# Layer-1 output projection: weight loads, the order of the query products, and the place of the second batch's product

### What is the reference?

```python
def _L1_xattn_ref(query, key, value, Wq, Wk, Wv, Wo):
    ...
    probs = jax.nn.softmax(scores, axis=-1)
    out = jnp.einsum('bhqk,bhkd->bhqd', probs, v)
    out = out.transpose(0, 2, 1, 3).reshape(b, sq, DIM)
    return out @ Wo

def _L1_ffn_ref(x, sign, scale):
    ...
    s = jax.nn.softplus(scale)
    return jnp.einsum('bsi,io->bso', x, sign) * s

x = x + _L1_xattn_ref(_layernorm(x, axis=-1), ctx_4096, ctx_4096, ...)
x = x + _L1_ffn_ref(_layernorm(x, axis=-1), L1_ffn_sign, L1_ffn_scale)
```

### Which lines change?

The loads of the output weights, of the stored attention outputs of batches 0 and 1 and of the sign weights are issued at the end of the turn that makes the last queries, and that turn makes the query products in steps 2 and 3 in place of 2 to 5. In the last heads turn the output weights are split from step 0 on, the product of batch 0 runs in steps 3 to 9, and that of batch 1 in steps 8 and 9, into a PSUM tile that takes the place of the two query banks. The last block opens with the product of batch 2, for which GpSimd's split of batch 2 comes ahead of the normalisation of batch 0; batch 3's attention output is loaded and split earlier.

```diff
--- before.py
+++ after.py
@@ -40,9 +40,10 @@
 KVD = KV1 * D1
 UQ = UH + BOT
 MASKED = 1e30
-WO_HIGH_AT = {3: (0,), 4: (1,), 5: (2,), 6: (3,), 7: (4, 5), 8: (6, 7)}
-WO_LOW_AT = {4: (0,), 5: (1,), 6: (2,), 7: (3,), 8: (4, 5), 9: (6, 7)}
-WO_USED_AT = {6: (0,), 7: (1,), 8: (2, 3), 9: (4, 5, 6, 7)}
+WO_HIGH_AT = {0: (0,), 1: (1,), 2: (2,), 3: (3,), 4: (4,), 5: (5,), 6: (6,), 7: (7,)}
+WO_LOW_AT = {1: (0,), 2: (1,), 3: (2,), 4: (3,), 5: (4,), 6: (5,), 7: (6,), 8: (7,)}
+WO_USED_AGAIN_AT = {8: (0, 1, 2, 3), 9: (4, 5, 6, 7)}
+WO_USED_AT = {3: (0,), 4: (1,), 5: (2,), 6: (3,), 7: (4, 5), 8: (6,), 9: (7,)}
 FFN_KEPT = 44 * 1024 // 4
 NORM_SHIFT = 256.0
 LN_EXP, EXP_TANH = "natural_log_exp_and_others", "exp_and_others"
@@ -1414,7 +1415,8 @@
         score_bank = [ctx.enter_context(nc.psum_tensor(f"b_score{i}", [P, HALF], F32)) for i in range(2)]
         turn_bank = ctx.enter_context(nc.psum_tensor("b_turn", [P, HALF], F32))
         out_bank = ctx.enter_context(nc.psum_tensor("b_out", [P, HALF], F32))
-        q_bank = [ctx.enter_context(nc.psum_tensor(f"b_q{i}", [P, HALF], F32)) for i in range(2)]
+        f.second_out = ctx.enter_context(nc.psum_tensor("b_q_wide", [P, DM], F32))
+        q_bank = [f.second_out[:, i * HALF:(i + 1) * HALF] for i in range(2)]
         wide = f.wide
         GCOL = REP * P
         NG = KV1
@@ -1517,10 +1519,20 @@
                 sems.zero_before(nc)
 
             def turn(eng, before, i, qk, ffn, first):
-                if i is not None and i.index == OWN - 1:
-
-                    need(sp, q_ready, i, 2)
-                    need(sp, x2_made, i, 1)
+                if first is not None and first.index > 1:
+                    load_x1(first)
+                if before is not None:
+                    if qk is not None:
+                        load_kv(qk)
+                    need(sp, o_copied, before, 2)
+                    sp.dma_start(o_dram[before.index], o_sb[before.odd][:, :, :].rearrange("p a b -> p (a b)")).then_inc(o_out.sems[before.odd], 16)
+                if ffn is not None:
+                    need(sp, x2_made, ffn, 1)
+                    sp.dma_start(x2_dram[ffn.index], x2[ffn.odd][:, :]).then_inc(x2_out.sems[ffn.odd], 16)
+                if qk is not None and qk.index == OWN - 1:
+
+                    need(sp, q_ready, qk, 2)
+                    need(sp, x2_made, qk, 1)
                     for n in range(KT // 2):
                         if n == 2:
                             for b in range(2):
@@ -1528,19 +1540,8 @@
                                 sp.dma_start(f.out_raw[b][:, :, :].rearrange("p t c -> p (t c)"),
                                              o_dram[b]).then_inc(next_loaded[0], 16)
                         sp.dma_start(next_raw[0][:, 2 * n:2 * n + 2], w["L1_xattn_Wo"][:, 2 * n:2 * n + 2]).then_inc(s_raw[n], 16)
-                if first is not None and first.index > 1:
-                    load_x1(first)
-                if before is not None:
-                    if qk is not None:
-                        load_kv(qk)
-                    need(sp, o_copied, before, 2)
-                    sp.dma_start(o_dram[before.index], o_sb[before.odd][:, :, :].rearrange("p a b -> p (a b)")).then_inc(o_out.sems[before.odd], 16)
-                if i is not None and i.index == OWN - 1:
                     for n in range(0, KT, 2):
                         sp.dma_start(next_raw[1][:, n:n + 2], w["L1_ffn_sign"][:, n:n + 2]).then_inc(next_loaded[1], 16)
-                if ffn is not None:
-                    need(sp, x2_made, ffn, 1)
-                    sp.dma_start(x2_dram[ffn.index], x2[ffn.odd][:, :]).then_inc(x2_out.sems[ffn.odd], 16)
 
             schedule(start, turn)(sp)
             f.x2_out, f.o_out = x2_out, o_out
@@ -1580,7 +1581,7 @@
                         pr = prob[:, g % 4].rearrange("p (r k) -> p r k", r=REP)
                         nc.gpsimd.tensor_tensor(pr, pr, s_inv[g % 2][:, :].unsqueeze(2).to_broadcast([P, REP, P]),
                                                 ALU.mult).then_inc(s_normed.sem, 1)
-                        if i.index == OWN - 1 and g in (3, 7):
+                        if i.index == OWN - 1 and g in (1, 5):
                             low_out(g // 4)
                 if first is not None:
                     add_h(first)
@@ -1674,15 +1675,17 @@
                                           probT[c][:, :], start=True, stop=True, tile_position=(0, c * D1))
                 mm.then_inc(o_ready.sem, 1)
 
-            def project_out(t):
+            def project_out(b, t):
                 if t == 0:
                     need(pe, x2_made, Batch(OWN - 1), 1)
-                    pe.wait_ge(f.uq_low_made, 3)
+                    pe.wait_ge(f.uq_low_made, 3 + b)
+                    if b == 1:
+                        need(pe, qT_low, Batch(OWN - 1), 2)
                 pe.wait_ge(s_wq_low, KT + t + 1)
                 for half in range(2):
                     cols = slice(half * HALF, (half + 1) * HALF)
-                    product(nc, wide[:, cols], [m[:, t] for m in f.out_hl[0]], [f.wo_hi[:, t, cols], wq[0][:, t, cols]],
-                            t == 0, t == KT - 1)
+                    product(nc, (wide, f.second_out)[b][:, cols], [m[:, t] for m in f.out_hl[b]],
+                            [f.wo_hi[:, t, cols], wq[0][:, t, cols]], t == 0, t == KT - 1)
 
             def start(eng, i):
                 pass
@@ -1716,7 +1719,11 @@
                         if s == 0:
                             turn_h2(qk)
                         elif 2 <= s <= 5:
-                            make_q(qk, (s - 2) // 2, s % 2)
+                            if qk.index < OWN - 1:
+                                make_q(qk, (s - 2) // 2, s % 2)
+                            elif s < 4:
+                                make_q(qk, s - 2, 0)
+                                make_q(qk, s - 2, 1)
                             if s == 4:
                                 turn_k(qk, 0)
                         elif s == 8:
@@ -1727,7 +1734,9 @@
                         weigh_values(before, i, 1)
                     if i is not None and i.index == OWN - 1:
                         for n in WO_USED_AT.get(s, ()):
-                            project_out(n)
+                            project_out(0, n)
+                        for n in WO_USED_AGAIN_AT.get(s, ()):
+                            project_out(1, n)
                     if first is not None and first.index > 1 and s == STEPS - 1:
                         turn_h(first)
 
@@ -1848,7 +1857,7 @@
                     if i is not None and i.index == OWN - 1:
                         for n in WO_HIGH_AT.get(s, ()):
                             high_wo(n)
-                        if s in (2, 6):
+                        if s in (1, 5):
                             high_out(s // 4)
                     if ffn is not None and ffn.index > 0:
                         if s == 0:
@@ -2057,7 +2066,7 @@
             return ctx.enter_context(nc.psum_tensor(f"c_{name}", [P, DM], F32))
 
         wide_bank("wide_kept")
-        o_wide, t_wide, s_wide = (f.wide, wide_bank("o_wide")), wide_bank("t_wide"), wide_bank("s_wide")
+        o_wide, s_wide, t_wide = (f.wide, f.second_out), wide_bank("s_wide"), wide_bank("t_wide")
         kept = sb("kept", [P, FFN_KEPT + DM])
         sb("ident_kept", [P, P])
         ident = f.ident
@@ -2111,18 +2120,17 @@
             def load_o(i):
 
                 need(sp, f.o_out, i, 1)
-                need(sp, o_ready, i.before(3), 1)
                 sp.dma_start(o_raw[i.odd][:, :, :].rearrange("p t c -> p (t c)"), o_dram[i.index]).then_inc(o_in.sems[i.odd], 16)
 
             load_x2(Batch(0))
             load_o(Batch(2))
             load_x2(Batch(1))
+            load_o(Batch(3))
             sp.dma_start(soft[:, 0:1], w["L1_ffn_scale"].partition_broadcast(P)).then_inc(s_scale, 16)
 
             def fill(eng, i):
                 load_x2(Batch(2))
                 load_x2(Batch(3))
-                load_o(Batch(3))
 
             def step(eng, i, nxt):
                 for half in range(2):
@@ -2157,12 +2165,12 @@
                 nc.gpsimd.tensor_tensor(ln[:, 3:4], ln[:, 2:3], ln[:, 1:2], ALU.mult).then_inc(ln_rs.sem, 1)
 
             def fill(eng, i):
-                pass
+                split_o(Batch(2))
 
             def step(eng, i, nxt):
                 norm(i)
-                if i.index < 2:
-                    split_o(i.after().after())
+                if i.index == 0:
+                    split_o(Batch(3))
 
             schedule(fill, step)(pool)
 
@@ -2199,18 +2207,16 @@
                 mm.then_inc(f_ready.sem, 1)
 
             def fill(eng, i):
-                out_proj(Batch(1), 0)
-                out_proj(Batch(1), 1)
+                out_proj(Batch(2), 0)
+                out_proj(Batch(2), 1)
                 turn_h(Batch(0))
-                out_proj(Batch(2), 0)
 
             def step(eng, i, nxt):
                 sign_proj(i, 0)
```

(11 more changed lines are left out.)

### Where does the old version spend its time?

The page is one execution under the profiler, slowest core; times in us unless marked ns, Lnnn a source line. Parts: engine busy times, 40 slices in busy tenths (PEclk is TensorE's granted clock), DMA queues, the critical chain, the costliest instruction groups (busy, mean ns, idle before and its releaser), DMA issues. The chain is left out here.

```text
span 1285.8 us, 18456 instructions; the slowest of 8 cores (1277.0 to 1285.8 us)
## 1 busy us (share of the span) xinstructions
PE 1214.9 (94%) x5802; PEld 892.7 (69%) x5802; DVE 1121.6 (87%) x1547; ACT 1043.6 (81%) x1865; POOL 947.9 (74%) x736
## 2 busy tenths in 40 slices
PE   4899999999999999999999999999988889987898
PEld 2577777777777777777777777777657666665687
DVE  5999999999999999999999999999878577867522
ACT  4699999999999999999999999999896456777411
POOL 3589999999998999999998899999886233225210
PEclk9999999999999999999999999999998799998999
DMA  5876666555655455465655555555744210027301
GB/s 152 163 159 132 139 145 159 126 133 135 130 123 126 115 128 135 115 133 127 139 127 131 115 116 140 123 121 117 174 125 141 91 56 18 25 92 260 115 25 41
DMA packets 166756, 156.50 MB, mean 122 GB/s; under 512 B 11906, under 2 KB 145860, under 8 KB 165380
## 3 DMA queue, kind: packets, MB, share of 16 engines
q1 hardware_dynamic: 166660, 155.33, 49.7%
HBM read 78.74 MB, written 9.44 MB: 69 GB/s over the span
## 5 line engine op out<-in xcount | busy, mean ns | idle before, releaser
L764 POOL TENSOR_TENSOR a_q_T_lo<-a_q_T_raw,a_q_T_hi 128x512 fp32r<-128x512 f32 x256 | 329.9, 1300 | 8.8 <-ACT a_q_T_raw L1110 7.7
L756 POOL TENSOR_TENSOR a_q_sm<-a_q_sm,a_q_inv 128x1024 f32<-128x1024 f32 x128 | 243.9, 1905 | 75.9 <-DVE a_q_inv L1337 75.8
L842 PE MATMUL a_qT_and_c<-a_k_expT,a_ctxT 128*128 128x512 f32 x512 | 261.3, 592 | 0.9 <-issue 0.9
L850 PEld LDWEIGHTS a_qT_and_c<-a_ident,a_q_sm 128*128 128x128 f32 x1024 | 126.5, 140 | 118.4 <-issue 95.4
L1109 ACT CAST a_q_T_hi<-a_qT_and_c 128x512 fp32r<-128x512 f32 x256 | 155.7, 608 | 40.9 <-PE a_qT_and_c L850 40.9
L1308 DVE TENSOR_REDUCE a_k_neg<-a_k_bank 128x1 f32<-128x1024 f32 x126 | 151.1, 1199 | 11.1 <-PE a_k_bank L97 8.7
L850 PE MATMUL a_qT_and_c<-a_ident,a_q_sm 128*128 128x128 f32 x1024 | 153.8, 273 | 6.9 <-ACT a_q_T_raw L1110 4.9
L1095 ACT ACTIVATE a_k_exp<-a_k_bank,a_k_neg 128x1024 f32<-128x1024 f32 x126 | 143.0, 1135 | 20.3 <-DVE a_k_neg L1308 20.1
L1325 DVE TENSOR_TENSOR a_q_sm<-a_q_wide,a_q_neg 128x1024 f32<-128x1024 f32 x128 | 156.4, 1222 | 3.0 <-PE a_qT_and_c L850 0.6
L1110 ACT COPY a_q_T_raw<-a_qT_and_c 128x512 f32<-128x512 f32 x256 | 158.5, 619 | 0.0
L1319 DVE TENSOR_REDUCE a_q_neg<-a_q_wide 128x16 f32<-128x1024 f32 x128 | 152.0, 1187 | 5.3 <-PE a_q_wide L97 5.1
(11 more groups left out here) (295 smaller groups left out, 2894.7 us busy)
## 6 DMA issues: line engine op xcount, KB each, us to landing
a_k_expT<-a_k_blocks SPq DMA_DIRECT2D x512, 128.0 KB, 3.3
a_ctx_raw<-in_ctx_dram SPq DMA_DIRECT2D x32, 512.0 KB, 4.7
a_x<-in_x_dram SPq DMA_DIRECT2D x32, 512.0 KB, 3.8
a_ctxT<-in_ctx_T_dram SPq DMA_DIRECT2D x32, 512.0 KB, 3.3
wq_raw<-in_L_xattn_Wq_dram SPq DMA_DIRECT2D x8, 512.0 KB, 7.2
wo_raw<-in_L_xattn_Wo_dram SPq DMA_DIRECT2D x4, 1024.0 KB, 11.5
sign_raw<-in_L_ffn_sign_dram SPq DMA_DIRECT2D x4, 1024.0 KB, 12.7
x_scratch<-a_o SPq DMA_DIRECT2D x4, 512.0 KB, 3.2
```

The source lines that it names most:

```text
L756: nc.gpsimd.tensor_tensor(sm, sm, q_inv[n % 2][:, :].unsqueeze(2).to_broadcast([P, 2 * H0, D0]), ALU.mult).then_inc(q_normed, 1)
L764: nc.gpsimd.tensor_tensor(lo, raw, hi.bitcast(F32), ALU.subtract).then_inc(q_low, 1)
L842: nc.tensor.matmul(c_bank[:, :], ctxT[i % 2][:, m], k_expT[i % 2][:, m], start=(m == 0), stop=(m == KT - 1)).then_inc(c_step, 1)
L850: mm = nc.tensor.transpose(qT_bank[:, t * P:(t + 1) * P], q_sm[s // 2 % NPAIR][:, at:at + P], ident[:, :])
```

### How long did it take before?

| | |
|---|---|
| time, median of 3 runs | 1289.24 us (1288.96 to 1290.06) |
| profiled execution, its own time | 1287.63 us |
| its span on the slowest core | 1285.8 us (cores 1277.0 to 1285.8) |
| TensorE matmul busy | 1214.9 us, 94% |
| VectorE, ScalarE, GpSimd busy | 87%, 81%, 74% |
| 1160 to 1180 us: TensorE, VectorE, ScalarE, GpSimd busy | 15.30, 15.73, 15.33, 11.08 us of 20 |
| 1180 to 1200 us: the same | 15.92, 10.08, 11.94, 6.81 us of 20 |
| 1240 to 1286 us: TensorE busy | 42.55 us of 46 |

### What was expected?

The prediction took TensorE to bound the stretch. A last heads turn 9.0 us longer less a last block 3.7 us shorter made 5.3 us longer: 1294 us, between 1287.5 and 1299.5.

### Faster or slower?

New time over old: 1.0106, so slower.

The changed kernel took 1302.4 us, the median of the fast ones among 5 runs (1301.52 to 1303.5), against 1288.96 us before on the same chip. The ratio is 1.0106 with a 95% interval of 1.0092 to 1.0120, by which it took 13.7 us longer, between 11.9 and 15.5. The prediction was 1294 us, at most 1299.5. (Runs in which one die ran at a lower clock are left out, here and in the experiments.)

A forecast was written before the change was run, and what follows sets the result against it.

The forecast's parts named there:

- what opens and what fills: Moved product fills last heads turn gaps behind ScalarE; opens a TensorE wait of 10.8 us at the last block's start.
- The last heads turn 9.0 us longer: Last heads turn: with the 11.0 us product moved in, the turn and the last block's start come 9.0 us later.
- cover 2 us of gaps: Last heads turn: earlier weights let batch 0's product cover about 2 us of the gaps behind ScalarE and others.
- The last block is 3.7 us shorter: Last block: loses 11.0 us of matmuls, gains 7.3 us of waiting, so 3.7 us shorter.
- the 10.8: Last block's start: TensorE stands 10.8 us for batch 2's loads (6.4 us), ScalarE (1.05 us) and GpSimd (3.34 us).
- The slow clock was paid before too: Last block: slow clock behind the opening wait, 0.43 us a matmul for some nine matmuls, was already paid before.
- Nothing to 2 us: Turn making the last queries: two steps instead of four crowd TensorE there and starve it behind, costing nothing to 2 us.
- this starving: Behind the query products made in two steps: TensorE is starved; nothing to 2 us taken for crowding and starving.
- what the earlier weight splits would give back: Earlier split of the weights may give back as much as the two-step queries cost, nothing to 2 us.
- Weight loads were not waited for: Weight loads: nothing waited for them, so their earlier start alone gives nothing.
- the opening's hole: Last block's start: TensorE has no ready work while batch 2's outputs are loaded and split, standing 10.8 us.

### Why was the prediction wrong?

The prediction gave 5.3 us longer, 1294 us; the kernel took 13.7 us longer. The direction was right, and so was the view of what opens and what fills at the two ends of the move; three sizes were off, all to the same side. By stages (medians of the eight cores) the query turn missed by 3.8 us, the last heads turn by 1.0 us and the last block by 4.3 us, 9.1 us together against 8.4 us in the times.

**The main cause: the moved product was work that covered a wait, and was put where it covers almost nothing.** Moved alone, batch 1's output product made the kernel 10.9 us longer (8.1 to 13.8), out of 13.7. In the last heads turn its 48 matmuls at 0.23 us are 11.0 us, and that turn grew by 9.8 us (median of the eight cores). In the last block the time of the product should have come back, and did not: that block was 0.5 us longer. TensorE, which began it at once before, started its first product 8.9 to 11.4 us into it (the eight cores), since nothing else was ready while the loads landed and were split.

**The last heads turn 9.0 us longer: nearly right.** It grew by 10.0 us. The prediction let the earlier weights cover 2 us of gaps, and TensorE did stand 1.8 us less in this turn (8.6 us, not 10.4). What the step left out is the clock. With every part of the change but the moved product, TensorE stood 2.3 us less, but its busy time grew by 1.6 us for the same work, at a granted clock of 0.82 instead of 0.91, and the turn was only 0.6 us shorter. The earlier splits also displace work: ScalarE does them between the softmax steps, and the longest wait for a score product grew from 1.72 us at most to 2.40 us at least.

**"The last block is 3.7 us shorter": the step that failed.** The sum put 11.0 us of matmuls gone against 7.3 us more of standing. Both terms came out near: 11.0 us of matmuls left, and on the slowest core TensorE, which stood 3.5 us there before, stood 11.2 us from the block's start to its first product (10.8 predicted; 10.0 on the median of the cores). That the 10.8 was so near is in part luck: ScalarE's split began 7.4 us into the block, not 6.4, and GpSimd's took 2.57 us, not 3.34. The sum lacked a third term, which the prediction did not mention. Before, half of batch 2's product stood between the turned rows of batch 0 and the first sign product, and covered the split of those rows by ScalarE and VectorE. With batch 2's product put whole ahead of the turn, the first sign product waits 2.36 us, on every core. On two cores of eight, the slowest among them, a second half-rate stretch of eight matmuls at 0.43 instead of 0.23 us follows, 1.6 us. From the slowest core before to the slowest after: -11.0 + 7.7 + 2.4 + 1.6 = +0.7 us, and 0.9 us measured. On the median of the cores TensorE stood 9.8 us more in the block and was busy 10.1 us less, not 11.0, at a granted clock of 0.92 instead of 0.98. With the rows turned between the two halves of the product again, the wait was gone, no core had a second stretch, and the block was 2.9 us shorter. "The slow clock was paid before too" was true in kind but not in size: less of it was paid before.

**"Nothing to 2 us" for the queries in two steps: mis-sized.** The turn that makes the last queries grew by 3.8 us, and with that part alone it grew by 3.9 us and the kernel was 5.2 us longer (2.3 to 8.0; 4.3 us by the medians). Each score product of the turn stands behind the query matmuls of its step. With 24 of them instead of 12, VectorE stood 3.98 and 5.12 us for two score products instead of 1.25 and 2.41 us; TensorE paid behind, with waits of 2.48 and 1.80 us, when no query work was left to cover the softmax, and with 1.3 us more for the same work at a lower clock (0.90 instead of 0.94). The prediction named this starving, but its sum took nothing for it, setting it against what the earlier weight splits would give back; they gave 0.6 us. This term alone is 3.8 us of the missing 8.4 us.

**"Weight loads were not waited for": right.** The loads went out at 1146.3 us instead of 1150.0 us. With queries, loads and earlier splits changed but the product left in place, the kernel was 3.7 us longer (2.2 to 5.3), no more than the queries account for.

**Is the opening's hole on the path?** Yes. With batch 2's output loaded early, TensorE's first product started 5.9 us into the block (median of the cores, 10.0 in the changed kernel), and the block fell from 88.0 to 84.2 us. It did not start at 4.8 us, when batch 2's split was ready, because the same PSUM tile still held batch 0's product, which waited for batch 0's rows. The product that was moved away wrote another PSUM tile, and its operands lay in SBUF: of the output products it was the one that could run from the block's first instant.

The Trainium skill, page "Perfetto Trace Analysis", section "Optimization Strategy", says that a kernel with several regimes may gain by interleaving them. The traces here agree in reverse: query products spread over four of the softmax steps gave a turn of 27.5 us, and over two of them one of 31.3 us.

### What carries over to other kernels?

Before a piece of ready work is moved, look at what its engine waits for right behind it: filler that stood in front of a load was worth its whole length here (11.0 us of product taken away, the block 0.5 us longer), and the same piece put behind most of a turn's gaps cost nearly its whole length (9.8 us). Do the same for the work that moves up into its place: ask which hand-over it used to cover (here the split of the turned rows), and put a half of it back there. Keep independent products spread over the steps of a chain that other engines carry; bunching them first starves those engines, and then this one.

### What did the runs show of the hardware?

A short wait was followed by a stretch at half rate on some cores, as a long one was on all. On the slowest core of the changed kernel, core 6, the nine matmuls behind the wait of 12.59 us are 0.63 us long in the rows (the first 0.80), at a pitch of 0.43 us instead of 0.23 us. Some 9 us after the clock had come back, TensorE turned batch 0's rows (1.03 us), stood 2.36 us, ran six matmuls at full rate and then eight at half rate. The granted clock of these stretches (it is the last but two of the columns, the numbers ahead being us of the stretch and busy us with instructions of TensorE, its weight loads, VectorE, ScalarE and GpSimd; behind it DMA share and GB/s) was:

```profile
1220.60:1224.20 3.60, 3.59 (x9) 2.81 (x10) 3.60 (x4) 2.93 (x4) 3.37 (x4) 0.50 0.19 73
1225.00:1236.00 11.00, 9.69 (x47) 7.87 (x45) 6.12 (x7) 2.49 (x4) 3.44 (x2) 1.00 0.00 0
1237.00:1238.40 1.40, 1.35 (x6) 1.14 (x7) 1.37 (x2) 0.00 (x0) 0.00 (x0) 1.00 0.00 0
1238.60:1241.40 2.80, 2.80 (x8) 2.22 (x7) 1.13 (x5) 0.23 (x1) 1.12 (x4) 0.50 0.00 0
```

So the clock is at one of two levels, 0.50 or 1.00 of full speed (1.2 and 2.4 GHz), and the 0.92 of the whole last block is a mean over both. Six of the eight cores stood the same 2.36 us at the same place and had no second stretch; what tells them apart in the rows is a first stretch of 10 to 14 matmuls instead of 9. The two other kernels that keep this wait (the product moved alone, batch 2 loaded early) show the same: a second stretch on seven of their sixteen cores, all with a first one of 6 to 9 matmuls, and none on the nine with 10 to 14. The Trainium skill, page "TensorE: Matmul & The Clock Gate", section "What's actually happening", has the same two levels and puts the low one behind idle time; the stretch behind the 12.59 us agrees.

GpSimd's normalisation of probabilities took 1.04 us when it began ahead of VectorE's split of a tile of the weights and 1.93 us when it began behind it; the split took 1.45 us in the first case and 1.19 us in the second, so the one that came second paid. GpSimd's timeline of the changed kernel:

```profile
1167.29 1.04 POOL L1582 TENSOR_TENSOR b_prob<-b_prob,b_s_inv 128x512 f32<-128x512 f32 x1 [7.46 <-DVE b_s_inv L1984]
1170.89 1.93 POOL L1582 TENSOR_TENSOR b_prob<-b_prob,b_s_inv 128x512 f32<-128x512 f32 x1 [2.57 <-DVE b_s_inv L1984]
```

and VectorE's, in the same stretch:

```profile
1167.96 1.45 DVE L1988 TENSOR_TENSOR wq_hi<-wo_raw,b_wo_hi 128x1024 fp32r<-128x1024 f32 x1 [0.75 <-ACT b_wo_hi L1832]
...
1170.73 1.19 DVE L1988 TENSOR_TENSOR wq_hi<-wo_raw,b_wo_hi 128x1024 fp32r<-128x1024 f32 x1
```

The Trainium skill, page "GPSIMD Engine Reference", section "Specifications", says that GpSimd shares its way to SBUF with VectorE and meets contention with VectorE instructions that read two SBUF operands. This split is such an instruction, and the rows agree. No run here took the splits away to measure what that costs the turn.

The sign weights, four transfers of 1 MB, landed 22.4 us behind their issue (median, slowest core) in the changed kernel against 12.7 us before. They were issued there from 1150.61 us, right behind the output weights, which landed 11.5 us behind their issue in both kernels. That the two shared the transfers' rate fits this; no run separates them.
